# A graph kernel's loads and casts reordered: when SyncE issues its loads and stores, a semaphore for the one-hots, ScalarE's order

## The chip, the cores and the metric

The kernel runs on one core of one Trainium2 chip. The time is the device time of one execution in microseconds; the kernel before took 15358.32 us (median of three runs, 15350.19 to 15367.17). The hardware profile that is read below is of one execution that took 15406.5 us, with a span of 15404.6 us from its first to its last instruction.

Engines: TensorE (PE in the profile, its weight loads PEld), VectorE (DVE), ScalarE (ACT), GpSimd (POOL), SyncE (SP). A q behind an engine's name (SPq, ACTq) is its sequencer, which issues DMAs and waits.

## The reference

The input is a graph of 6250 nodes with 48 features and 200000 edges sorted by destination. A gated message pass is followed by four attention layers and one degree-normalised convolution. What matters here, cut from the reference:

```python
msg = gate * h[dst] * (cw * mj)[:, None]            # gate stage
agg = segment_sum(msg, src, N)
for i in range(4):                                   # layers
    score = (qi * kj).sum(-1) + 0.1 * (edge_attr * qi[:, :40]).sum(-1) + logm[dst]
    smax  = segment_max(score, src, N)
    es    = exp(minimum(score - smax[src], 20.0))
    denom = segment_sum(es, src, N)
    alpha = es / (denom[src] + 1e-10)
    aggi  = segment_sum(alpha[:, None] * m, src, N)
```

## The kernel before

Edges are packed into 456 groups of 512 (128 partitions, 4 edges each). Gathers from a block of 125 nodes and sums over it are matmuls with one-hot matrices: `oh` (edge by node) for sums and `ohT` (node by edge) for gathers. They are made once, stored in DRAM (`xohT_d`, `yohT_d`, `yoh_d`) and loaded again in each layer. `yoh_d` holds per group the one-hots and a second half, `far_off`, that is 0 where a one-hot is 1 and -1e30 elsewhere.

The stages in order: sorting the edges (until about 2700 us), the far ends of the first message pass, the gate stage, then four layers of a dense part, a far stage (456 groups) and a pair stage (228 pairs of groups), then the last convolution. Every engine has its program written out by hand as a loop body over steps; semaphores tie them. `run_steps` unrolls 8 slots (U), `run_pairs` 6 (R); `u` is the slot of step `i`. `sem_inc(held, 1)` after a wait carries no meaning for others.

*Gate stage.* SyncE's `body(i)` waits until slot `u` is free: three stores of step i-8 have landed (`slot_io`: `yoh_d` and `yohT_d` from ScalarE, `far_off` to `yoh_d` from SyncE), `g_vals` and `g_mult` of that step. It loads the records (L1307) and the block's table (`own<-ei_d`, L1308) and then calls `store(i-4)`: far_off (L1315, after `g_far`) and, after a wait for the accumulator `g_acc` (L1317), the accumulator (L1318). VectorE's `body(i)` makes the one-hots of step i+2 (L1083) and far_off (L1352), the weights of step i, and adds the sums of step i-1 to the accumulator (L1381).

*Pair stage.* The running maximum of the scores, `peaks`, is carried from pair to pair. For pair i the engines work in lock step, and what follows is in step i unless another is named. SyncE's `load` waits for `l_agg` of pair i-6 (the last reader of the slot), loads `ohT2` (L1662), two tables `own` (L1666) and `pair_oh` (L1667), all four counted on `y_in`, 64 in all; then `store(i-6)` of the accumulators (L1673). GpSimd gathers the far rows (L1733) and, for pair i-4 of its own count, forms `drop` (L1713), the remainder of the maximum (L1716), the exponent of the older sums' factor in `arg` (L1720) and the lowest part (L1721). TensorE: `flip_tops(i-1)` (L2065), `queries(i+1)` (L2055, waits for `y_in`, reads `ohT2` and `own`), `gather_max(i-2)` (L2074, reads `ohT2`), `sums(i-3)` (L2085, reads `pair_oh`). ScalarE: `high(i-2)` (L1956), `highs(i-3)` (L1983), `middle(i-2)` (L1960, after GpSimd's L1716), four masks (L1971, read the far_off half of `pair_oh` and the scores), `middles(i-3)` (L1988), four masks, `exps(i-2)` (L1976, 10 columns, the last two the factors of older sums). VectorE: products (L1797), `higher(i-1)` (L1808, reads all masks), `weigh(i-3)` (L1832, reads `es`), `highest(i-1)` (L1813), scores (L1803), `under(i-3)` (L1838), L1818, L1854, L1823, L1854, `lowest(i-3)` (L1843, reads what L1988 wrote), `shifted(i-2)` (L1828, writes `arg`).

Of the kernel before, what the change touches and what calls it, by code (L numbers as in the profile page):

```python
# [8 lines left out]
ALU = mybir.AluOpType  # L9
ACT = mybir.ActivationFunctionType  # L10
AX = mybir.AxisListType
ds = bass.ds
# [3 lines left out]
NP = N // NB  # L16
P = 128
J = 4
EG = P * J
UNITS = (E + NB * NB * (J - 1)) // J  # L20
NG = (UNITS + NB * (P - 1)) // P
NG += -NG % 8
PAD_UNIT = NG * P
U = 8
# [39 lines left out]
def before_step(per_step, i, u, slots=U):  # L64

    return per_step // slots * (i - u)
# [38 lines left out]
        return self.turn + self.at // R  # L105


def run_pairs(eng, body):

    rounds = (PAIRS - 1) // R  # L110
    for i in range(R):
        body(Pair(0, i), i)
    with eng.Fori(1, rounds) as t:
        for u in range(R):
            body(Pair(t, u), u)
    for i in range(rounds * R, PAIRS):
        body(Pair(0, i), i % R)


def after_pair(per_step, l, i):  # L120

    return per_step * (PAIRS // R * l + i.round()) + per_step
# [14 lines left out]
def at_least(i, k):  # L137

    return fixed(i) is None or fixed(i) >= k
# [12 lines left out]
def build(nc, x, src, dst, ea, weight, z, mult, Wq, gq, bq, Wk, gk, bk, Wm, Wu, go, bo,  # L152
          F1W, F1b, F2W, F2b, gn, bn, emb, adapt, W1, b1, out):
    ctx = ExitStack()
    with ctx:
# [6 lines left out]
        def sem(name):  # L162
            return ctx.enter_context(nc.semaphore(name))
# [279 lines left out]
        with nc.Block() as block:  # L443
# [156 lines left out]
            def _(v):  # L600
# [16 lines left out]
                v.memset(eps[:, :], 1.0e-5)  # L617
                v.memset(half_pi[:, :], 3.141592653589793 / 2.0)
                for s in range(R):
                    v.memset(arg[s][:, :], 0.0)  # L620
                v.memset(acc_t[:, :], 0.0)
                v.memset(blk_row[:, 0:1], -1.0)
                v.wait_ge(consts, 11)
# [479 lines left out]
        def of_block(table, b, width):  # L1103

            return table[ds(b, 1), :, 0:width].rearrange("a p c -> p (a c)")
# [189 lines left out]
        with nc.Block() as block:  # L1295
            @block.sync
            def _(sp):
                def body(i, u):
                    if at_least(i, U):
                        sp.wait_ge(slot_io[u], before_step(48, i, u) + before_step(32, NG, 0))  # L1300
                        sp.sem_inc(held, 1)
                        sp.wait_ge(g_vals, i - U + 1)
                        sp.sem_inc(held, 1)
                        sp.wait_ge(g_mult, i - U + 1)
                        sp.sem_inc(held, 1)
                    b = block_of(sp, 0, i)
                    sp.dma_start(rec_f[u], of_group(rec_g, i)).then_inc(rec_in[u], 16)  # L1307
                    sp.dma_start(own[u][:, 0:PARTS * EMB], of_block(ei_d, b, PARTS * EMB)).then_inc(rec_in[u], 16)  # L1308
                    if at_least(i, 4):
                        store(i - 4, (u - 4) % U)  # L1310

                def store(i, u):
                    sp.wait_ge(g_far, i + 1)
                    sp.sem_inc(held, 1)
                    sp.dma_start(yoh_d[ds(i, 1), :, EG:2 * EG].rearrange("a p c -> p (a c)"), far_off[u]).then_inc(slot_io[u], 16)  # L1315
                    sp.wait_ge(g_acc, i + 1)
                    sp.sem_inc(held, 1)  # L1317
                    sp.dma_start(of_group(acc_d, i), acc[u]).then_inc(stored[u], 16)  # L1318
                for s in range(U):
                    sp.sem_inc(stored[s], 16)  # L1320
                run_steps(sp, body, NG)
                for i in range(NG - 4, NG):
                    store(i, i % U)
                for u in range(U):
                    sp.wait_ge(stored[u], SUMMED)
                sums_of_blocks(sp, 0, 0, NB // 2, a_sums)
# [181 lines left out]
        n_tab = sem("n_tab")  # L1508
        n_out = sem("n_out")
        a_agg = sem("a_agg")  # L1510
        l_high = s_turn
        l_rem = s_pick
        l_mid = s_silu
# [96 lines left out]
        with nc.Block() as block:  # L1610
            @block.sync
            def _(sp):
                with sp.Fori(0, LAYERS) as l:
# [43 lines left out]

                    def load(i, u):
                        if at_least(i, R):
                            sp.wait_ge(l_agg, i + base - R + 1)  # L1660
                            sp.sem_inc(held, 1)
                        sp.dma_start(ohT2[u].rearrange("p (a n) -> p a n", a=G),  # L1662
                                     yohT_d[ds(i * G, G), :, :].rearrange("a p n -> p a n")).then_inc(y_in[u], 16)
                        for g in range(G):
                            b = block_of(sp, 0, i * G + g)
                            sp.dma_start(own[u][:, g * PARTS * QW:(g + 1) * PARTS * QW], of_block(own_d, b, PARTS * QW)).then_inc(y_in[u], 16)  # L1666
                        sp.dma_start(pair_oh[u].rearrange("p (a n) -> p a n", a=G),  # L1667
                                     yoh_d[ds(i * G, G), :, :].rearrange("a p n -> p a n")).then_inc(y_in[u], 16)

                    def store(i, u):  # L1670
                        sp.wait_ge(l_acc, G * (i + base + 1))
# [3 lines left out]

                    def body(i, u):
                        load(i, u)
                        if at_least(i, R):
                            store(i - R, u)
                    run_pairs(sp, body)  # L1680
                    for i in range(PAIRS - R, PAIRS):
                        store(Pair(0, i), i % R)
                    for u in range(R):
                        sp.wait_ge(kept[u], SUMMED + before_pair(16, l, Pair(0, PAIRS)))
# [5 lines left out]
            def _(pool):  # L1690
                with pool.Fori(0, LAYERS) as l:
# [17 lines left out]
                    def parted(i, u):  # L1709
                        s = u % 2  # L1710
                        pool.wait_ge(l_max, MAXES * (i + base) + 2)
                        pool.sem_inc(held, 1)
                        pool.tensor_tensor(drop[s][:, :], peaks[0:NP, ds(i * G, G)], fresh[0:NP, ds(i * G, G)], ALU.add)  # L1713
                        pool.wait_ge(l_high, i + base + 1 + CHAIN)
                        pool.sem_inc(held, 1)
                        pool.tensor_tensor(below_hi[s][:, :], peaks[0:NP, ds(i * G + 1, G)], parts[s][:, :, 0],  # L1716
                                           ALU.subtract).then_inc(l_rem, 1)
                        pool.wait_ge(l_mid, i + base + 1 + CHAIN)
                        pool.sem_inc(held, 1)
                        pool.tensor_tensor(arg[u][0:NP, GJ:GJ + G], drop[s][:, :], peaks[0:NP, ds(i * G + 1, G)], ALU.subtract)  # L1720
                        pool.tensor_tensor(parts[s][:, :, 2], below_hi[s][:, :], parts[s][:, :, 1],  # L1721
                                           ALU.subtract).then_inc(l_low, 1)

# [194 lines left out]
            def _(act):  # L1918
                with act.Fori(0, LAYERS) as l:
# [42 lines left out]
                    def mask(i, u, js):  # L1962
                        s = u % 2
                        if js[0] == 0:
                            act.wait_ge(l_score, i + base + 1)
                            act.wait_ge(y_in[u], KEYED[u] + after_pair(64, l, i))
                            if at_least(i, 2):
                                act.wait_ge(l_top, i + base - 1)
                            act.sem_inc(held, 1)
                        for j in js:  # L1970
                            act.activation(masked[s][:, j, :], pair_hots[u][:, 1, j // J, j % J, :], ACT.Identity,  # L1971
                                           bias=score[u][:, j:j + 1]).then_inc(l_mask, 1)

                    def exps(i, u):
                        act.wait_ge(l_arg, i + base + 1)
                        act.activation(es[u][:, :], arg[u][:, :], ACT.Exp).then_inc(l_es, 1)  # L1976

                    def highs(i, u):
                        s = u % 2
# [10 lines left out]
                    def step(i, u, now, two, three_):  # L1990
                        b, c = (u - 2) % R, (u - 3) % R
                        if two:
                            high(i - 2, b)
                        if three_:
                            highs(i - 3, c)
                        if two:
                            middle(i - 2, b)
                        if now:
                            mask(i, u, range(0, J))
                        if three_:  # L2000
                            middles(i - 3, c)
                        if now:
                            mask(i, u, range(J, GJ))
                        if two:
                            exps(i - 2, b)
                    run_pairs(act, lambda i, u: step(i, u, True, at_least(i, 2), at_least(i, 3)))
# [12 lines left out]
            def _(pe):  # L2019
                with pe.Fori(0, LAYERS) as l:  # L2020
# [24 lines left out]
                    pe.wait_ge(x_done, l + 1)  # L2045

                    def queries(i, u):
                        pe.wait_ge(y_in[u], KEYED[u] + after_pair(64, l, i))
                        if at_least(i, 2):
                            pe.wait_ge(l_prod, i + base - 1)  # L2050
                        pe.sem_inc(held, 1)
                        for j in range(GJ):
                            for k in range(PARTS):
                                at = (j // J * PARTS + k) * QW
                                mm = pe.matmul(own_bank[u % 2][:, j * QW:(j + 1) * QW], ohT2[u][0:NP, j * P:(j + 1) * P],  # L2055
                                               own[u][0:NP, at:at + QW], start=(k == 0), stop=(k == PARTS - 1))
                        mm.then_inc(l_own, 1)
# [323 lines left out]
```

## Time and profile before

| | busy us | share of the span |
|---|---|---|
| TensorE matmul | 9337.5 | 61% |
| VectorE | 9759.7 | 63% |
| ScalarE | 6233.6 | 40% |
| GpSimd | 8357.2 | 54% |
| span of the profiled execution | 15404.6 | |
| its time / median of three runs | 15406.5 / 15358.32 | |

Busy time leaves out DMA-issuing and semaphore instructions, so SyncE has no busy time; its waits have their own view. Times are us from the span's start. A row of the timeline gives start, length, engine, line, operation, output<-input and count; in brackets stands how long the engine was idle before and what released it. A windows row gives the stretch and its length, then the busy us of PE, PEld, DVE, ACT and POOL with their instructions, the granted TensorE clock, the DMA share and GB/s. A row of the waits reads: who waited, for whom, us in total, times, longest. When a wait is for several semaphores, the one that came last is named.

### The profile page before, as it was taken

What the parts mean: (1) busy time and instruction counts of PE and PEld (TensorE: products, weight loads), DVE (VectorE), ACT (ScalarE), POOL (GpSimd) and SP (SyncE); (2) the same over time, 40 slices, a digit from 0 to 9 for tenths busy, and PEclk for the clock granted to TensorE, in tenths of its full rate; (3) what the DMA queues carried; (4) which work ended last, traced back from release to release, by engine and by line L of the source; (5) the groups of instructions that cost most, each with busy time, mean ns of one, the idle gap of its engine ahead of it and who ended that gap; (6) DMA issues with size and microseconds to landing.
All of it is one profiled execution on the core that took longest, in us unless ns stands there. A gap on an engine that the chain in (4) does not pass through costs nothing. (4 is left out here: it accounts for less than half of the span.)

```text
span 15404.6 us, 517229 instructions
## 1 busy us (share of the span) xinstructions
PE 9337.5 (61%) x128847; PEld 7756.7 (50%) x128847; DVE 9759.7 (63%) x34746; ACT 6233.6 (40%) x20389; POOL 8357.2 (54%) x11661
## 2 busy tenths in 40 slices
PE   2288887665666646666556566466665566664543
PEld 1155554555666645555545555455555455553333
DVE  5766666666666662488742788525886438884566
ACT  0133333333333322466622666324665226663321
POOL 2377777443222217666547566276664466663775
PEclk7555555555555557655567555575555665555555
DMA  7244444998666649988779888599886898884976
GB/s 238 56 118 118 118 118 111 300 298 228 190 190 190 190 115 365 312 238 233 211 218 371 234 239 232 133 371 297 238 239 184 261 355 235 235 235 122 255 163 111
DMA packets 3504824, 3336.37 MB, mean 217 GB/s; under 512 B 1395956, under 2 KB 3019872, under 8 KB 3504340
## 3 DMA queue, kind: packets, MB, share of 16 engines
q1 hardware_dynamic: 2452813, 1800.50, 41.0%
q0 software_dynamic: 344288, 824.24, 20.2%
q10 hardware_dynamic: 707488, 708.92, 13.4%
q8 instruction: 98, 1.61, 0.0%
q14 instruction: 137, 1.11, 0.0%
HBM read 2288.89 MB, written 1043.04 MB: 216 GB/s over the span
## 5 line engine op out<-in xcount | busy, mean ns | idle before, releaser
L1699 POOL DMA_INDIRECT own<-far_d,idx x1824 | 1724.3, 945 | 1482.9 <-issue 1064.7
L1065 POOL DMA_INDIRECT rec_d<-rec,idx x1564 | 1554.4, 994 | 708.4 <-issue 476.7
L1971 ACT ACTIVATE meta<-big_a,score 128x128 f32<-128x128 bf16 x4864 | 1543.8, 388 | 229.1 <-DVE score L1803 227.8
L1733 POOL DMA_INDIRECT tab<-xrow_d,idx x1216 | 1173.5, 965 | 506.9 <-issue 402.8
L2065 PE MATMUL p_mT<-ident,meta 128*128 128x128 f32 x1824 | 623.6, 445 | 1106.7 <-DVE meta L1813 1106.7
L1337 POOL DMA_INDIRECT tab<-xrow_d,idx x456 | 432.0, 947 | 1478.6 <-DVE idx L1392 1425.4
L1479 PE MATMUL p_agg<-work,meta 128*128 128x49 f32 x3648 | 872.4, 414 | 588.0 <-DVE acc L1381 437.5
L1095 PE MATMUL p_t<-own,hots 125*128 125x98 bf16 x10944 | 843.3, 248 | 559.5 <-DMA own<-far_d,idx 217.8
L1479 PEld LDWEIGHTS p_agg<-work,meta 128*128 128x128 f32 x3648 | 812.0, 328 | 623.9 <-issue 623.9
L1095 PEld LDWEIGHTS p_t<-own,hots 125*128 125x128 bf16 x10944 | 723.3, 121 | 667.0 <-issue 659.9
L1083 DVE TENSOR_SCALAR hots<-row_iota,rec 128x128 bf16<-128x128 bf16 x3648 | 683.3, 262 | 510.2 <-DMA own<-ei_d 484.6
L1983 ACT ACTIVATE rec<-work 128x392 bf16<-128x392 f32 x912 | 483.2, 530 | 1072.6 <-DVE work L1832 1072.6
L1720 POOL TENSOR_TENSOR arg<-drop,peaks 125x2 f32<-125x2 f32 x912 | 426.4, 468 | 873.1 <-ACT parts L1960 873.1
L1780 DVE SCALAR_TENSOR_TENSOR tab<-rec,p_t 128x160 f32<-128x160 f32 x912 | 293.8, 322 | 944.6 <-PE p_t L1095 813.7
L1095 PE MATMUL p_agg<-own,hots 125*128 125x98 bf16 (+1 forms) x8208 | 647.7, 252 | 384.2 <-DMA own<-far_d 158.4
L2065 PEld LDWEIGHTS p_mT<-ident,meta 128*128 128x128 f32 x1824 | 263.5, 204 | 1225.0 <-issue 1208.8
L1095 PE MATMUL p_mg<-own,hots 125*128 125x98 bf16 (+1 forms) x8208 | 645.1, 251 | 366.9 <-DMA own<-far_d 157.4
L1971 ACT ACTIVATE meta<-hots,score 128x128 f32<-128x128 bf16 x2432 | 771.2, 388 | 168.8 <-DVE score L1803 168.3
L1095 PEld LDWEIGHTS p_agg<-own,hots 125*128 125x128 bf16 x8208 | 545.6, 125 | 483.2 <-issue 478.6
L1843 DVE TENSOR_TENSOR rec<-work,rec 128x392 bf16<-128x392 f32 x912 | 517.2, 567 | 422.0 <-ACT rec L1988 416.0
L1095 PEld LDWEIGHTS p_mg<-own,hots 125*128 125x128 bf16 x8208 | 544.3, 125 | 463.3 <-issue 459.5
L854 DVE SCALAR_TENSOR_TENSOR hots<-row_out,tab,below 128x128 bf16<-128x128 f32 (+3 forms) x1564 | 767.1, 545 | 0.0
(366 smaller groups left out, 27885.1 us busy)
## 6 DMA issues: line engine op xcount, KB each, us to landing
xrow_d<-tab ACTq DMA_DIRECT2D x1824, 196.0 KB
big_a<-yoh_d SPq DMA_DIRECT2D x608, 512.0 KB
hots<-xohT_d SPq DMA_DIRECT2D x1824, 128.0 KB
hots<-yohT_d SPq DMA_DIRECT2D x608, 256.0 KB
hots<-yoh_d SPq DMA_DIRECT2D x304, 512.0 KB
rec<-xea_d SPq DMA_DIRECT2D x1824, 80.0 KB
row_out<-keyT_d SPq DMA_DIRECT2D x391, 256.0 KB
rec<-rec_d SPq DMA_DIRECT2D x456, 182.0 KB
```

The lines of the kernel that those rows point to most:

```text
L854: ins = v.scalar_tensor_tensor(out=equal(s, j)[0:w, :, 0:w], in0=keyT[u % KR][0:w, 0:j + 1, 0:w], scalar=keys[0:w, ds(i * J + j, 1)], in1= ...
L1065: pool.indirect_dma_start(out=rec_d[:, :], out_offset=bass.IndirectOffsetOnAxis(ap=idx[u][0:w, j:j + 1], axis=0), in_=rec_w[u][0:w, j, :], ...
L1083: ins = v.tensor_scalar(place[:, j, :], row_iota[:, :], tile[:, j, col:col + 1], None, ALU.is_equal)
L1095: mm = pe.matmul(bank[:, j * width:(j + 1) * width], hotT[0:NP, j * P:(j + 1) * P], table[0:NP, k * width:(k + 1) * width], start=(k == 0) ...
L1337: pool.indirect_dma_start(out=row_f[u][:, 0:J * GW], out_offset=None, in_=xgate_d[:, :], in_offset=bass.IndirectOffsetOnAxis(ap=idx[u][:, ...
L1479: mm = pe.matmul(p_agg[:, 0:VW], ohf[u % S][:, j, :], gvals[u % 2][:, j, :], start=(j == 0), stop=(j == J - 1))
L1699: pool.indirect_dma_start(out=own[u][:, :], out_offset=None, in_=far_rows, in_offset=bass.IndirectOffsetOnAxis(ap=idx[u][:, 2:3], axis=0)) ...
L1733: pool.indirect_dma_start(out=pair_f[u][:, g * J * KW:(g + 1) * J * KW], out_offset=None, in_=xrow_d[:, :], in_offset=bass.IndirectOffsetO ...
L1843: v.tensor_tensor(v3[s][:, 2], frest[s], v3[s][:, 1], ALU.subtract).then_inc(l_v3, 1)
L1971: act.activation(masked[s][:, j, :], pair_hots[u][:, 1, j // J, j % J, :], ACT.Identity, bias=score[u][:, j:j + 1]).then_inc(l_mask, 1)
L1983: act.activation(v3[s][:, 0], fvals[s], ACT.Copy).then_inc(l_vhi, 1)
L2065: mm = pe.transpose(p_mT[s][:, g * P:(g + 1) * P], tops[s][:, g, :], ident[:, :])
```

## The change

SyncE's `store` in the gate stage goes from four steps back to seven (U-1). In the pair stage the one-hots get their own semaphore `y_hot` and are loaded in a call of their own one body later, still after `l_agg`; the first part of `load` waits for `l_mg` (gather_max) in place of `l_agg`, and the accumulator stores go from six bodies back to eight. SyncE's loop has two unrolled turns ahead of it, not one. ScalarE runs `middle` before `highs` and splits its masks 2 + 6, not 4 + 4. GpSimd's L1720 goes; ScalarE forms the factor with one exponential per group, exp(drop - peaks), and the large exponential covers 8 columns.

```diff
-def run_pairs(eng, body):
+def run_pairs(eng, body, first=1):
     rounds = (PAIRS - 1) // R
-    for i in range(R):
-        body(Pair(0, i), i)
-    with eng.Fori(1, rounds) as t:
+    for i in range(first * R):
+        body(Pair(0, i), i % R)
+    with eng.Fori(first, rounds) as t:
...
-                    v.memset(arg[s][:, :], 0.0)
+                    v.memset(es[s][:, :], 1.0)
...
-                    if at_least(i, 4):
-                        store(i - 4, (u - 4) % U)
+                    if at_least(i, U - 1):
+                        store(i - U + 1, (u + 1) % U)
...
+        y_hot = slot_io
+        HOT = before_step(80, NG, 0)
...
                     def load(i, u):
                         if at_least(i, R):
-                            sp.wait_ge(l_agg, i + base - R + 1)
+                            sp.wait_ge(l_mg, i + base - R + 1)
                             sp.sem_inc(held, 1)
...
+                    def load_hots(i, u):
+                        if at_least(i, R):
+                            sp.wait_ge(l_agg, i + base - R + 1)
+                            sp.sem_inc(held, 1)
                         sp.dma_start(pair_oh[u].rearrange("p (a n) -> p a n", a=G),
-                                     yoh_d[ds(i * G, G), :, :].rearrange("a p n -> p a n")).then_inc(y_in[u], 16)
+                                     yoh_d[ds(i * G, G), :, :].rearrange("a p n -> p a n")).then_inc(y_hot[u], 16)
...
                         load(i, u)
-                        if at_least(i, R):
-                            store(i - R, u)
-                    run_pairs(sp, body)
+                        if at_least(i, 1):
+                            load_hots(i - 1, (u - 1) % R)
+                        if at_least(i, R + 2):
+                            store(i - R - 2, (u - 2) % R)
+                    run_pairs(sp, body, 2)
+                    load_hots(Pair(0, PAIRS - 1), (PAIRS - 1) % R)
...
-                        pool.tensor_tensor(arg[u][0:NP, GJ:GJ + G], drop[s][:, :], peaks[0:NP, ds(i * G + 1, G)], ALU.subtract)
...
-                            act.wait_ge(y_in[u], KEYED[u] + after_pair(64, l, i))
+                            act.wait_ge(y_hot[u], HOT + after_pair(16, l, i))
...
                         act.wait_ge(l_arg, i + base + 1)
-                        act.activation(es[u][:, :], arg[u][:, :], ACT.Exp).then_inc(l_es, 1)
+                        act.sem_inc(held, 1)
+                        for g in range(G):
+                            act.activation(es[u][0:NP, GJ + g:GJ + g + 1], peaks[0:NP, ds(i * G + (1 + g), 1)], ACT.Exp,
+                                           bias=drop[u % 2][:, g:g + 1], scale=-1.0)
+                        act.activation(es[u][:, 0:GJ], arg[u][:, 0:GJ], ACT.Exp).then_inc(l_es, 1)
...
                             high(i - 2, b)
+                            middle(i - 2, b)
                         if three_:
                             highs(i - 3, c)
-                        if two:
-                            middle(i - 2, b)
                         if now:
-                            mask(i, u, range(0, J))
+                            mask(i, u, range(0, 2))
                         if three_:
                             middles(i - 3, c)
                         if now:
-                            mask(i, u, range(J, GJ))
+                            mask(i, u, range(2, GJ))
...
-                        pe.wait_ge(y_in[u], KEYED[u] + after_pair(64, l, i))
+                        pe.wait_ge(y_in[u], KEYED[u] + after_pair(48, l, i))
```

## Rows read from the trace of the kernel before

**Rows 1.** Windows of gate and first pair stage: busy us, PEclk, DMA share, GB/s.

```profile
...
3679.00:5595.00 1916.00, 1243.51 (x10944) 1182.11 (x10944) 1302.18 (x5920) 659.12 (x1824) 432.01 (x456) 0.50 0.66 189
6388.00:7684.00 1296.00, 802.26 (x16872) 703.71 (x16872) 1034.51 (x2736) 861.28 (x2965) 804.63 (x1596) 0.50 0.81 231
```

**Rows 2.** One line's instructions, pair stage: ns min/median/max, first, last start.

```profile
...
L1808 DVE TENSOR_TENSOR meta<-meta x161: 682/691/693, 6601.4 to 7494.6; 128x512 f32<-128x512 f32 x161
```

**Rows 3.** Timeline, all engines, pair stage, undisturbed steps.

```profile
...
6900.43 0.68 DVE L1808 TENSOR_TENSOR meta<-meta 128x512 f32<-128x512 f32 x1
...
6905.49 0.69 DVE L1808 TENSOR_TENSOR meta<-meta 128x512 f32<-128x512 f32 x1
...
6906.10 0.56 DVE L1832 SCALAR_TENSOR_TENSOR work<-es,rec 128x392 f32<-128x392 f32 x1
...
6907.50 0.48 POOL L1720 TENSOR_TENSOR arg<-drop,peaks 125x2 f32<-125x2 f32 x1 [0.80 <-ACT parts L1960]
6907.66 1.28 ACT L1971 ACTIVATE meta<-big_a,score 128x128 f32<-128x128 bf16 x4 [0.34 <-DVE score L1803]
...
6908.84 0.51 ACT L1988 ACTIVATE rec<-work 128x392 bf16<-128x392 f32 x1
...
6909.26 1.26 ACT L1971 ACTIVATE meta<-big_a,score 128x128 f32<-128x128 bf16 x4
...
6910.43 0.20 ACT L1976 ACTIVATE es<-arg 128x10 f32<-128x10 f32 x1
...
6910.65 0.69 DVE L1808 TENSOR_TENSOR meta<-meta 128x512 f32<-128x512 f32 x1
```

**Rows 4.** Waits of all engines, pair stage, 6600 to 7500 us.

```profile
...
DVE rec L1843 <- ACT rec L1988: 72.6, 160, 0.5
...
PE p_x L2055 <- DMA big_a<-yoh_d: 22.7, 17, 2.0
...
PE p_x L2055 <- DMA hots<-yoh_d: 12.0, 11, 1.4
```

**Rows 5.** Timeline, pair stage: one-hot load issued, queries that waited for it.

```profile
...
6909.40 0.38 SPq L1667 DMA_DIRECT2D big_a<-yoh_d  x1
...
6914.27 1.16 PE L2055 MATMUL p_own<-own,big_b 125*128 125x49 bf16 x24 [1.29 <-DMA big_a<-yoh_d]
```

**Rows 6.** Gate stage: line L1381, SyncE's waits, SyncE's issues in one step.

```profile
...
L1381 DVE SCALAR_TENSOR_TENSOR acc<-acc,keep,p_agg x334: 255/259/263, 4003.3 to 5398.8; 128x49 f32<-128x49 f32 x167
...
SPq L1317 <- DVE acc L1381: 271.4, 296, 1.9
...
4991.16 0.35 SPq L1315 DMA_DIRECT2D yoh_d<-big_a  x1
4991.95 0.35 SPq L1318 DMA_DIRECT2D acc_d<-acc  x1
4993.67 0.35 SPq L1307 DMA_DIRECT2D rec<-rec_d  x1
```

**Rows 7.** Waits of SyncE's queue, pair stage, 6600 to 7500 us.

```profile
...
SPq L1661 <- PE p_t L2085: 85.0, 81, 1.9
SPq L1661 <- PE p_agg L2085: 61.9, 80, 1.6
```

**Rows 8.** Timelines: gate stage's first step, its loop, end of a far stage.

```profile
...
3679.93 0.35 SPq L1308 DMA_DIRECT2D own<-ei_d  x1
...
3682.12 0.74 DVE L1083 TENSOR_SCALAR hots<-row_iota,rec 128x128 bf16<-128x128 bf16 x4 [3.17 <-DMA own<-ei_d]
...
4606.10 0.35 SPq L1308 DMA_DIRECT2D own<-ei_d  x1
...
4609.03 0.74 DVE L1083 TENSOR_SCALAR hots<-row_iota,rec 128x128 bf16<-128x128 bf16 x4 [1.16 <-DMA own<-ei_d]
...
6385.21 0.88 ACTq L1936 DMA_DIRECT2D xrow_d<-tab  x2
6387.86 0.39 SPq L1662 DMA_DIRECT2D hots<-yohT_d  x1
```

More of the change, by code:

```diff
@@ L1321, in _ @@
                 run_steps(sp, body, NG)
-                for i in range(NG - 4, NG):
+                for i in range(NG - U + 1, NG):
                     store(i, i % U)
@@ L1677, in body @@
                         load(i, u)
-                        if at_least(i, R):
-                            store(i - R, u)
-                    run_pairs(sp, body)
-                    for i in range(PAIRS - R, PAIRS):
+                        if at_least(i, 1):
[4 more added lines that the diff above has]
+                    load_hots(Pair(0, PAIRS - 1), (PAIRS - 1) % R)
+                    for i in range(PAIRS - R - 2, PAIRS):
                         store(Pair(0, i), i % R)
```

## The prediction

> **What bounds the kernel now.** I first split the span by stage. Two stages are touched: the gate stage (1916 us) and the pair stage, once per layer, 1296 to 1300 us each, the first of the four shown [rows 1]. In neither is an engine full: in the first pair stage VectorE is busy 1034.51 of 1296 us, ScalarE 861.28, TensorE 802.26, and the DMA share is 0.81. So what counts is what each step waits for.
>
> In the pair stage the operation on L1808 runs once per pair: 161 starts from 6601.4 to 7494.6 make (7494.6 - 6601.4) / 160 = 5.58 us a pair [rows 2]. In a step that DMA does not disturb, L1808 starts at 6905.49 and again at 6910.65, 5.16 us later [rows 3]; the step before took 5.06. The waits say where the rest goes: TensorE waits before its query matmuls (L2055) for the one-hot loads in four rows, the first 22.7 and the last 12.0 us, 76.5 us together over 161 pairs, 0.48 us a pair [rows 4]. That is 5.58 less 5.10. A disturbed step shows it singly: the one-hots were issued by SyncE at 6909.40 and the queries began at 6914.27, 1.29 us late [rows 5]. The queries do not read those one-hots; they wait because one semaphore counts four transfers.
>
> What sets the 5.1 us of an undisturbed step? The chain in [rows 3]: maximum L1808 at 6905.49, weighing L1832 at 6906.10, scores (L1803, two instructions later), masks from 6907.66, cast L1988 at 6908.84, masks again from 6909.26 for 1.26 us, to 6910.52; the next L1808 starts at 6910.65. It is a circle through VectorE and ScalarE. Beside it VectorE waits 72.6 / 161 = 0.45 us a pair for L1988 before its last subtraction [rows 4]. That wait is not on the circle: L1808 would still wait for the last mask.
>
> In the gate stage L1381 runs once per step: (5398.8 - 4003.3) / 333 = 4.19 us [rows 6]. VectorE waits for DMA before its one-hots; the load in question is issued only after SyncE has waited for the accumulator of four steps back, 271.4 us in 334 steps, 0.81 us each [rows 6]. SyncE's own unblocked work is thus 4.19 - 0.81 = 3.38 us a step.
>
> **The change, part by part.**
>
> *Pair stage, loads.* A slot's transposed one-hots and own table are now loaded when gather_max has read the slot (PE step i-4), no longer when sums has (step i-3), and the queries count only these 48. Their issue moves from one step and a few us ahead of the queries to more than two steps ahead. The plain one-hots are issued in the next body, after the next pair's loads; the reader is the mask, about three 5.1 us steps after the release, less 2 us. In [rows 5] the old issue to use took 4.87 us; before it SyncE needs at most its whole body (4.92 us, below), so 9.8 us are needed and 3 x 5.1 - 2 = 13.3 there. The 0.48 us goes. What is late next is the mask circle at 5.06 to 5.16. Gain (5.58 - 5.10) x 912 = 440 us; between 5.06 and 5.30, 475 and 255 us.
>
> *SyncE's queue.* The split adds one wait and one count a pair. SyncE's unblocked body is 5.58 - (85.0 + 61.9) / 161 = 4.67 us [rows 7]. A gap with a wait in it is 4991.95 - 4991.16 - 0.35 = 0.44 us [rows 6], part of which is there without a wait: so +0.1 to +0.44, I take 0.25, 4.92 us. That is still under 5.10, at the upper end 5.11. The accumulator stores go two bodies later; nobody needs them sooner than four.
>
> *ScalarE.* Two one-column exponentials a pair are added, 0.2 us each by the 0.20 us of the exponential in [rows 3], 912 x 0.4 = 365 us of work. They follow the last mask, so the exponentials end at about 6910.63 + 0.4 = 6911.03 where L1832 starts 0.61 us after L1808, at about 6911.26: hidden with 0.2 us to spare, and if the cover went it would cost up to 0.2 x 912 = 180 us. middle before highs: it waits for GpSimd's L1716, which may push highs by 0 to 0.3 us; behind it stand highs and the masks, but the masks wait for the scores longer than that. Masks 2 + 6 in place of 4 + 4: L1988 ends 0.64 us earlier and the 0.45 us wait of VectorE disappears, off the circle: zero. The circle keeps eight masks and one cast.
>
> *GpSimd.* It loses L1720, 0.48 us a pair [rows 3], not on the circle: zero. Memsets of es for arg: zero.
>
> *Gate stage.* The stores move from four steps back to seven back, so SyncE no longer waits for the accumulator. But load i+1 waits until all stores of step i-7 have landed, and the far_off store of step i-7 is now issued in body i, right before. The old slack of three steps becomes none: every body waits for one store's whole round trip. Its length: far_off issue to accumulator issue 0.79 us and that issue 0.35, so the slot wait is reached 1.14 us after far_off [rows 6]; I take 1.0, since the accumulator wait inside the 0.79 will be long satisfied. The remaining 3.38 - 1.0 = 2.38 us of body follow. Step = L + 2.38, with L the landing time of far_off. The trace has no row for L. Near rows: the last 196 KB row store of a layer, issued about 6385.21 + 0.88 - 0.35 = 6385.74, had released SyncE before its load at 6387.86, with some 0.3 us of its own work between: 1.8 us on a quiet chip; 128 KB would be about 1.65 [rows 8]. Load: the own table was used 2.19 us after issue in the quiet first step and 2.93 us in the loop, 0.74 more [rows 8]. So L is 1.65 to 2.93 (the loaded load itself); I take 2.1, nearest the quiet store with part of the load. Step 4.48 in place of 4.19: 0.29 x 448 = +130 us, between (4.03 - 4.19) x 448 = -70 and (5.31 - 4.19) x 448 = +500 us.
>
> Here the Trainium skill (DMA: Bandwidth & Descriptors, Anatomy of one DMA) speaks against the change: a completion that must be confirmed by HBM costs most of a fixed 2.0 us, plus the bytes at 436 GB/s. For 128 KB this gives an estimate of L = 2.3 us and a gate stage 220 us longer. The trace's quiet store at 1.8 us is below that, its loaded table load at 2.93 above.
>
> **Sum.** On the profiled execution, 15404.6 - 440 + 130 = 15095 us. Its run took 15406.5 us, 48 above the median of the three runs, so 15047 us, taken as 15050.
>
> **The rivals.**
> 1. *The store round trip takes it all back* (slower). Place: SyncE's slot wait in the gate stage. It decides from L = 2.8 us, where (2.8 + 2.38 - 4.19) x 448 = 444 us cancels the pair stage. Against: 1.8 us quiet. For: 2.93 us of the loaded load, with 256 KB of ScalarE's stores and the gather in flight at the same time. At L = 3.1: +578 - 440, about 15500 us. Chance 0.12.
> 2. *The pair stage stays tied to transfers or SyncE.* Denser steps ask for 5.58 / 5.10 x 0.81 = 0.89 of the DMA engines; if the one-hots or the row gathers then come late, or SyncE's body grows over the circle, a pair takes 5.35: -210 + 130, 15280 us. For: SyncE is at 4.92 of 5.10. Against: undisturbed steps run at that rate already. Chance 0.12.
> 3. *The store wait hides.* If far_off lands within about 1.2 us, the gate stage falls to what VectorE and TensorE need: VectorE is busy 1302.18 / 456 = 2.86 us a step [rows 1], with its short gaps and its exchange with TensorE an estimated 3.5 us: -310 - 440, 14610 us. Against: no store or load in the trace landed so fast. Chance 0.07.
> 4. *The change does not do what it says in the pair stage*: the queries still wait, for the own table behind other transfers, and the pair stays at 5.58. Then only +130: 15490 us. Chance 0.04.
>
> **Chances.** Forecast 0.65, centre 15050, own range 14950 to 15230. With two tenths left out, mainly rivals 1, 3 and 4, and the gate stage's bounds taken in, the range is 14800 to 15330. This kernel can be told from no change from about 0.2% on, 31 us. Faster by more: 0.65 + 0.08 of rival 2 + 0.07, and 0.01 of rival 1 = 0.81; within: 0.07; slower: 0.12.
>
> **What would show it.** Right: L1808 at 5.05 to 5.15 us a pair, no DMA wait before L2055, the L1988 wait of VectorE under 0.1 us, exponentials done before L1832 wants them. In the gate stage SyncE's accumulator wait gone, a wait of SyncE for the yoh_d store in its place, L1381 at about 4.5 us. Wrong: L1381 at 3.5 (rival 3) or over 5.2 (rival 1); L1808 waiting for es; masks waiting for the one-hots; SyncE without idle time in the pair stage (rival 2).

## The result and the profile after

The changed kernel took 15213.45 us (median of four runs, 15204.86 to 15221.73) against 15362.11 us before: a ratio of 0.9904, 95% interval 0.9887 to 0.9921. A second comparison, on another chip and in five rounds, gave 15221.32 against 15387.49 us, 0.9895 (0.988 to 0.991). So it is faster by 149 and 166 us, where 312 were forecast: the sign was right, the size about half.

The windows of the changed kernel, each cut at the first load of a stage and at the first load of the block sums that follow it (columns as in [rows 1]):

```profile
3680.00:5799.00 2119.00, 1277.08 (x10944) 1187.34 (x10944) 1289.32 (x5924) 659.03 (x1824) 431.13 (x456) 0.50 0.61 171
6588.00:7787.00 1199.00, 793.67 (x16872) 724.87 (x16872) 1045.42 (x2736) 931.02 (x3421) 751.72 (x1368) 0.50 0.85 250
8586.00:9785.00 1199.00, 794.06 (x16872) 725.23 (x16872) 1044.14 (x2736) 931.04 (x3421) 750.04 (x1368) 0.50 0.85 250
10582.00:11781.00 1199.00, 793.97 (x16872) 725.09 (x16872) 1043.84 (x2736) 931.11 (x3421) 749.95 (x1368) 0.50 0.85 250
12580.00:13778.00 1198.00, 794.00 (x16872) 725.13 (x16872) 1044.52 (x2736) 931.09 (x3421) 748.73 (x1368) 0.50 0.85 250
```

The gate stage, with nearly the same busy times as in [rows 1], is 2119 - 1916 = 203 us longer. The first pair stage is 97 us shorter; all four together went from 1296.6 + 1299.3 + 1290.2 + 1297.6 = 5184 us to 4795 us, 389 us less, cut in the same way. Net -186 us. (The two profiled spans differ by 201.5 us; the rest is small differences elsewhere, and the profiled execution of before lay 44 us above its median.)

The pair stage's chain in the timeline of the changed kernel, two steps; the lines moved by 9 to 13, so L1817 is the maximum (L1808 before), L1841 the weighing, L1980 the masks, L2001 the cast (L1988 before), L1987 and L1989 the exponentials:

```profile
7100.75 0.71 DVE L1817 TENSOR_TENSOR meta<-meta 128x512 f32<-128x512 f32 x1 [0.22 <-ACT meta L1980]
...
7101.38 0.55 DVE L1841 SCALAR_TENSOR_TENSOR work<-es,rec 128x392 f32<-128x392 f32 x1
...
7102.02 0.21 ACT L1969 ACTIVATE parts<-below_hi 125x2 bf16<-125x2 f32 x1 [0.74 <-POOL below_hi L1726]
7102.13 0.51 ACT L1996 ACTIVATE rec<-work 128x392 bf16<-128x392 f32 x1
7102.19 0.55 DVE L1812 TENSOR_REDUCE score<-meta 128x8 f32<-128x392 f32 x1
...
7102.93 0.69 ACT L1980 ACTIVATE meta<-big_a,score 128x128 f32<-128x128 bf16 x2 [0.29 <-DVE score L1812]
...
7103.53 0.51 ACT L2001 ACTIVATE rec<-work 128x392 bf16<-128x392 f32 x1
...
7103.95 1.85 ACT L1980 ACTIVATE meta<-big_a,score 128x128 f32<-128x128 bf16 x6
...
7105.71 0.46 ACT L1987 ACTIVATE es<-peaks,drop 125x1 f32 x2
...
7105.83 0.71 DVE L1817 TENSOR_TENSOR meta<-meta 128x512 f32<-128x512 f32 x1 [0.23 <-ACT meta L1980]
...
7106.08 0.19 ACT L1989 ACTIVATE es<-arg 128x8 f32<-128x8 f32 x1
...
7106.47 0.55 DVE L1841 SCALAR_TENSOR_TENSOR work<-es,tab 128x392 f32<-128x392 f32 x1
```

One step is 7105.83 - 7100.75 = 5.08 us. VectorE's only pause in it is 0.23 us for the last mask. The exponentials end at 7106.27, 0.20 us before the weighing at 7106.47, as forecast. The waits over 6800 to 7700 us (first SyncE's, then all engines') have no row of TensorE waiting for a one-hot or a table load and none of VectorE waiting for the cast on L2001:

```profile
SPq L1663 <- PE p_mg L2086: 62.7, 142, 1.2
```

```profile
...
ACT meta L1980 <- DVE score L1812: 54.0, 170, 0.5
...
DVE meta L1817 <- ACT meta L1980: 33.4, 146, 0.3
```

L1817 starts 175 times from 6802.1 to 7699.1, a step of 897.0 / 174 = 5.155 us, against 5.58 [rows 2]. SyncE waits 62.7 / 175 = 0.36 us a pair, so its body is 4.80 us. The DMA share is 0.85 over a stage.

In the gate stage, SyncE's waits over 4000 to 5400 us (in place of L1317 in [rows 6]), the waits of all engines, and a step of the timeline:

```profile
SPq L1301 <- DMA yoh_d<-big_a: 414.0, 299, 2.6
```

```profile
...
DVE hots L1083 <- DMA own<-ei_d: 471.5, 301, 2.4
```

```profile
...
4600.44 0.35 SPq L1315 DMA_DIRECT2D yoh_d<-big_a  x1
...
4601.05 0.35 SPq L1318 DMA_DIRECT2D acc_d<-acc  x1
...
4603.92 0.35 SPq L1307 DMA_DIRECT2D rec<-rec_d  x1
...
4604.45 0.35 SPq L1308 DMA_DIRECT2D own<-ei_d  x1
...
4607.32 0.74 DVE L1083 TENSOR_SCALAR hots<-row_iota,rec 128x128 bf16<-128x128 bf16 x4 [1.51 <-DMA own<-ei_d]
```

The wait for the accumulator is gone and one for the far_off store stands in its place, 414.0 / 300 = 1.38 us a step where the old one took 0.81. L1381 runs 300 times from 4004.4 to 5398.1: 1393.7 / 299 = 4.66 us, against 4.19. VectorE's row names the table load as what it waited for, and so does 4607.32; yet SyncE issued its loads later: the records' load follows the accumulator store by 4603.92 - 4601.05 = 2.87 us, where it is 4993.67 - 4991.95 = 1.72 us in [rows 6]. A releaser row names the last link; the cause was one engine further back.

### The profile page after: what moved, and what is told of

It reads as the page before. It is cut to its first block and busy times, and to the rows that moved or that the text cites. A ratio compares the mean times of both kernels' runs of the same rounds, so it can differ in the third digit from the quotient of the medians.

```text
span 15203.1 us, 520804 instructions
## 1 busy us (share of the span) xinstructions
PE 9348.0 (61%) x128847; PEld 7857.0 (52%) x128847; DVE 9786.9 (64%) x34746; ACT 6512.8 (43%) x22213; POOL 8138.5 (54%) x10749
## 5 line engine op out<-in xcount | busy, mean ns | idle before, releaser
L1980 ACT ACTIVATE meta<-big_a,score 128x128 f32<-128x128 bf16 x4864 | 1544.2, 388 | 174.5 <-DVE score L1812 173.5
L1742 POOL DMA_INDIRECT tab<-xrow_d,idx x1216 | 1208.0, 993 | 484.8 <-POOL idx L1717 275.1
L1337 POOL DMA_INDIRECT tab<-xrow_d,idx x456 | 431.1, 945 | 1677.4 <-DVE idx L1392 1625.1
L1980 ACT ACTIVATE meta<-hots,score 128x128 f32<-128x128 bf16 x2432 | 771.1, 388 | 169.0 <-DVE score L1812 105.4
L1950 ACT ACTIVATE tab<-p_t 128x232 f32<-128x232 f32 x912 | 332.7, 365 | 1052.6 <-DVE tab L1789 959.0
L1817 DVE TENSOR_TENSOR meta<-meta 128x512 f32<-128x512 f32 x912 | 638.3, 700 | 188.9 <-ACT meta L1980 188.9
L1173 POOL DMA_INDIRECT rec<-rec_d,idx x456 | 432.7, 949 | 543.8 <-DVE meta L1189 350.0
```

The source lines that it names most:

```text
L1173: pool.indirect_dma_start(out=rec_f[u], out_offset=None, in_=rec_u, in_offset=bass.IndirectOffsetOnAxis(ap=idx[u][:, 0:1], axis=0)).then_i ...
L1337: pool.indirect_dma_start(out=row_f[u][:, 0:J * GW], out_offset=None, in_=xgate_d[:, :], in_offset=bass.IndirectOffsetOnAxis(ap=idx[u][:, ...
L1742: pool.indirect_dma_start(out=pair_f[u][:, g * J * KW:(g + 1) * J * KW], out_offset=None, in_=xrow_d[:, :], in_offset=bass.IndirectOffsetO ...
L1817: v.tensor_tensor(four[:, :, 0:2, :], four[:, :, 0:2, :], four[:, :, 2:4, :], ALU.max).then_inc(l_two, 1)
```

## The experiments

Each ratio is to the kernel before on the same chip in the same job; stages are cut as above. Absolute times of different jobs are not compared, since the kernel before itself took 15418.14, 15352.55 and 15387.49 us in the three jobs.

**1. The gate stage's stores back at four steps, all else as changed.**

```diff
-                    if at_least(i, U - 1):
-                        store(i - U + 1, (u + 1) % U)
+                    if at_least(i, 4):
+                        store(i - 4, (u - 4) % U)
...
```

> The changed kernel with the gate stage's stores back at four steps; all else as changed. Theory (the store's round trip stands before each load: 4.66 us a step against 4.19): the gate stage returns to about 1916 us from 2119, SyncE's wait for the yoh_d store goes and the one for the accumulator returns, the pair stages stay at 1199 us; total 15213 - 203 = 15010 us. Rival (the gate stage lost time to something else of the change, such as a different start of the stage): it stays over 2050 us and the total near 15210.

Measured 15036.57 against 15418.14 us, 0.9753 (0.9736 to 0.9769). Its windows:

```profile
3688.00:5608.00 1920.00, 1244.66 (x10944) 1182.59 (x10944) 1303.97 (x5920) 659.35 (x1824) 432.37 (x456) 0.50 0.66 189
6400.00:7600.00 1200.00, 793.75 (x16872) 725.00 (x16872) 1045.80 (x2736) 931.02 (x3421) 753.59 (x1368) 0.50 0.88 250
```

and SyncE's waits in the gate stage:

```profile
SPq L1317 <- DVE acc L1381: 276.0, 290, 2.0
```

The gate stage is back at 1920 us, the pair stage unchanged. The loss goes with the distance of the gate stage's stores alone.

**2. The gate part alone, on the kernel before.** The same edit the other way round.

> The kernel before with the gate stage's stores seven steps back, nothing else. Theory: the gate stage goes from 1916 to about 2119 us, pair stages stay at 1296 us, total 15362 + 203 = 15565 us. Rival (the part is harmless alone and loses only beside the rest): total within 30 us of 15362.

Measured 15627.53 against 15418.14 us, 1.0138 (1.0122 to 1.0155): slower by 209 us, with a gate stage of 2133 us. The losing half of the change is thus separate from the winning one, and its 209 us agree with the 203 of the first profile's window.

**3. far_off four steps back, the accumulator seven.**

```diff
+                    if at_least(i, 4):
+                        store_far(i - 4, (u - 4) % U)
                     if at_least(i, U - 1):
                         store(i - U + 1, (u + 1) % U)
 
-                def store(i, u):
+                def store_far(i, u):
                     sp.wait_ge(g_far, i + 1)
                     sp.sem_inc(held, 1)
                     sp.dma_start(yoh_d[ds(i, 1), :, EG:2 * EG].rearrange("a p c -> p (a c)"), far_off[u]).then_inc(slot_io[u], 16)
+
+                def store(i, u):
                     sp.wait_ge(g_acc, i + 1)
...
```

> The changed kernel with the two stores of the gate stage parted: far_off four steps back, the accumulator seven. Neither wait is then late: far_off has three steps to land, the accumulator was made three steps ago. Theory: both waits of SyncE vanish, the step falls to what VectorE and TensorE need, an estimated 3.5 us by VectorE's 2.86 us busy and its exchange with TensorE: gate stage about 1600 us, total 15213 - 520 = 14690 us. Rival (loads land too late whatever SyncE does, as the 471.5 us of VectorE's wait for the table in 300 steps may suggest): the step stays at 4.1 us or more and the total at 14970 or more.

Measured 14674.0 against 15418.14 us, 0.9519 (0.9503 to 0.9535). Its gate window, and the waits over 4000 to 5000 us:

```profile
3681.00:5236.00 1555.00, 1214.41 (x10944) 1176.79 (x10944) 1294.34 (x5920) 657.80 (x1824) 434.41 (x456) 0.50 0.87 233
```

```profile
...
PE p_agg L1485 <- DVE acc L1387: 201.0, 282, 1.5
DVE hots L1083 <- DMA own<-ei_d: 57.2, 105, 1.4
```

SyncE has no wait left in its view, and the step is (4996.5 - 4002.0) / 292 = 3.41 us. TensorE's sums still wait 201.0 / 293 = 0.69 us a step for VectorE's accumulator; that this exchange sets the new step is likely but was not tried. The idea of the change was right for this stage; its distance was not.

**4. The pair stage's loads alone, on the kernel before.** SyncE's `load`, `load_hots` and `store` and the semaphore `y_hot` as changed; ScalarE, GpSimd and the gate stage as before.

> The kernel before with the pair stage's loads, their semaphore and SyncE's store order as changed; ScalarE, GpSimd and the gate stage as before. Theory (the one-hots' landing was the whole loss, the casts' order lies off the circle of masks): pair stages at about 1199 us each, VectorE waiting again about 0.45 us a pair for L1988's cast, total 15362 - 389 = 14973 us. Rival (the reordered casts carry part of the gain, since VectorE's wait for the cast is on the path once DMA is not): pair stages at 1240 us or more, total 15140 or more.

Measured 15015.8 against 15418.14 us, 0.9738 (0.9721 to 0.9754). Its first pair window and VectorE's groups over 6800 to 7500 us:

```profile
6395.00:7591.00 1196.00, 794.91 (x16872) 724.96 (x16872) 1027.89 (x2736) 847.32 (x2965) 809.27 (x1596) 0.50 0.90 251
```

```profile
L1818 DVE TENSOR_TENSOR meta<-meta 128x512 f32<-128x512 f32 x136 | 94.0, 691 | 5.2
L1853 DVE TENSOR_TENSOR rec<-work,rec 128x392 bf16<-128x392 f32 x136 | 77.1, 567 | 61.1 <-ACT rec L1998 61.1
```

SyncE's part gives the whole gain, 402 us. Its pieces, the earlier issue, the count of 48 in place of 64 and the later accumulator stores, were not tried apart. VectorE waits 61.1 / 136 = 0.45 us a pair for the cast here, as before the change, and the stage is none the longer for it: the wait is not on the circle, the chain of masks and maximum that repeats each step.

**5. The casts, exponentials and GpSimd's dropped subtraction alone.** The kernel before with ScalarE's and GpSimd's programs as changed.

> The kernel before with ScalarE's new order, the factor's own exponentials and GpSimd's dropped subtraction; all loads and stores as before. Theory (VectorE's wait for the cast lies off the circle of masks, and without the loads the stalled steps are set by DMA): pair stages at 1296 us within 10, total within 30 us of the kernel before. Rival (the shortened wait for the cast gives time by itself): 0.2 us a pair or more, total 180 us or more below it.

Measured 15277.73 against 15352.55 us, 0.9951 (0.9934 to 0.9968): 75 us faster, outside what I expected. The first pair stage took 1267 us where the kernel before has 1296. So with late loads the casts do give something. Among the 160 steps of [rows 2]'s stretch of the kernel before, 54 exceed 5.5 us with a mean of 6.44; here 72 of 164 do, with a mean of 5.83. In this kernel the waits are:

```profile
...
DVE arg L1829 <- PE p_mg L2078: 78.3, 99, 1.7
...
PE p_x L2059 <- DMA big_a<-yoh_d: 41.8, 48, 1.5
...
PE p_own L2059 <- DMA big_a<-yoh_d: 11.8, 22, 1.3
```

So the long steps are more in number but less long: it looks as if a late load now costs less of the chain behind it. That reading is argued, not shown, and which of the three edits does it was not tried.

**6. Seven masks for eight, on the changed kernel.**

```diff
-                        v.wait_ge(l_mask, GJ * (i + base + 1))
+                        v.wait_ge(l_mask, (GJ - 1) * (i + base + 1))
...
-                            mask(i, u, range(2, GJ))
+                            mask(i, u, range(2, GJ - 1))
```

It leaves out a mask that the maximum needs, so it does not compute what the reference does; it serves to measure alone.

> The changed kernel with the eighth mask of each pair left out (the last edge of each four in the second group enters the maximum unmasked), to shorten the circle by one mask of 0.32 us. Theory (the masks set the step; VectorE waits 0.23 us for the last one): the step falls from 5.155 us by that wait, to about 4.92 us, and no further since VectorE then has no idle time; pair stages 1145 us, total 200 us below the changed kernel. Rival (SyncE's body, 4.8 us, or transfers hold the step): it stays at 5.1 us.

Measured 14987.95 against 15352.55 us, 0.9761 (0.9742 to 0.9781), 1.4 points below the changed kernel's 0.9904. The first pair window and L1817 over 6800 to 7700 us:

```profile
6587.00:7733.00 1146.00, 794.02 (x16872) 725.37 (x16872) 1035.41 (x2736) 867.24 (x3193) 786.40 (x1368) 0.50 0.88 262
```

```profile
L1817 DVE TENSOR_TENSOR meta<-meta x183: 682/692/791, 6803.3 to 7698.3; 128x512 f32<-128x512 f32 x183
```

That is 895.0 / 182 = 4.918 us, the 4.92 expected: the step lost the 0.23 us wait and not the whole 0.32 us of a mask. The masks hold the step, and VectorE's own order is next, some 0.23 us behind: its waits no longer have a row for a mask. TensorE, SyncE and transfers, which now move 262 GB/s, allow the shorter step.

**7. Stores six steps back, on the changed kernel.**

```diff
-                    if at_least(i, U - 1):
-                        store(i - U + 1, (u + 1) % U)
+                    if at_least(i, 6):
+                        store(i - 6, (u + 2) % U)
...
```

> The changed kernel with the gate stage's stores six steps back, one less than changed. Each slot's far_off then has one whole body to land before the load that waits for it. Theory (what costs is that the last store before a load is the one it waits for, not the number of stores or their lateness): the wait of SyncE vanishes, the step is about 3.4 us as with far_off four and the accumulator seven back, gate stage about 1560 us, total 560 us below the changed kernel. Rival (late stores as such cost): between 4.0 and 4.66 us a step.

Measured 14639.12 against 15352.55 us, 0.9534 (0.9515 to 0.9553); in five rounds on another chip 14651.32 against 15387.49 us, 0.9523 (0.951 to 0.9536; run 10 below). The gate window is

```profile
3678.00:5229.00 1551.00, 1214.10 (x10944) 1177.04 (x10944) 1292.63 (x5920) 657.99 (x1824) 434.74 (x456) 0.50 0.86 234
```

and L1381 runs 295 times from 4003.3 to 4999.2, 3.39 us a step, with no wait of SyncE. One step of distance less saves 2119 - 1551 = 568 us. Late stores as such cost nothing: what costs is that the store seven steps back is the very one for which the next load waits.

**8. far_off seven back, but ahead of its body's loads.**

```diff
+                    if at_least(i, U - 1):
+                        store_far(i - U + 1, (u + 1) % U)
                     b = block_of(sp, 0, i)
                     sp.dma_start(rec_f[u], of_group(rec_g, i)).then_inc(rec_in[u], 16)
...
```

> The changed kernel with the gate stage's far_off store still seven steps back, but issued ahead of the two loads of its body, not behind them. SyncE's own body (about 2 us of issues and address work) then covers the landing of about 2.3 us almost wholly. Theory: a step of 3.4 to 3.6 us, gate stage 1560 to 1640 us, a wait of SyncE for the yoh_d store of 0.3 us a step or less. Rival (a store that shares the queue ahead of the loads delays the loads by its own 128 KB): 4.0 us or more.

Measured 14662.54 against 15352.55 us, 0.955 (0.953 to 0.9569). SyncE's waits over 4000 to 5000 us, and the gate window:

```profile
SPq L1301 <- DMA yoh_d<-big_a: 25.1, 67, 1.4
```

```profile
3675.00:5256.00 1581.00, 1214.56 (x10944) 1177.43 (x10944) 1295.99 (x5920) 658.62 (x1824) 435.86 (x456) 0.50 0.83 230
```

The wait is still there but falls from 1.38 us a step to 25.1 / 291 = 0.09 us. The same store at the same distance costs 30 us more than six steps back, and not 568, when SyncE's own work lies between it and the wait: in this trace the store's last semaphore increment comes about 2.7 us after its issue, and SyncE is through the slot wait about 2.8 us after it. The three remedies, distance, parting and order in the body, agree that the cost was the store's uncovered landing.

**9. The changed kernel again, five rounds.**

> The changed kernel itself, timed in five rounds beside the kernel before. By the stages of its profile (gate stage 203 us longer, four pair stages 389 us shorter) it should be about 186 us below the kernel before, a ratio of 0.988; the first comparison gave 0.9904 with an interval from 0.9887 to 0.9921. Theory (the profiles' stages give the true difference): 0.987 to 0.989. Rival (something outside these stages gave back 40 us or more): 0.990 or above.

Measured 0.9895 (0.988 to 0.991), just outside the 0.987 to 0.989 that I gave, but its interval holds 0.988. Its gate stage, cut at its own first loads, took

```profile
3679.00:5809.00 2130.00, 1278.61 (x10944) 1187.92 (x10944) 1288.47 (x5920) 659.50 (x1824) 430.51 (x456) 0.50 0.62 170
```

2130 us, 11 more than in the first profile, and its four pair stages 4798.5 us, 4 more. Against the profile of before that is 214 - 385 = -171 us, close to the timed -166: the theory had the gate stage too short.

**10. Stores six back, five rounds.**

> The changed kernel with the gate stage's stores six steps back, timed in five rounds: the casts as changed. Theory: 0.953 of the kernel before, as in two rounds.

Measured 14651.32 us, 0.9523 (0.951 to 0.9536).

**11. Loads as changed, stores six back, no casts.** Beside the kernel of 10 in the same job.

> The kernel before with the pair stage's loads as changed and the gate stage's stores six steps back; ScalarE's order, the exponentials and GpSimd's subtraction as before. It differs from the kernel with stores six back by the casts and exponentials alone. Theory (once the loads are early the step is set by the circle of masks, which the casts do not touch: 5.150 us with the loads alone, 5.157 us with both): equal within 15 us. Rival (the 75 us that the casts gave without the loads remain): 50 us or more slower than the kernel with the casts.

Measured 14638.2 against 15387.49 us, 0.9516 (0.9503 to 0.9529), 13 us below the kernel with the casts and within the 15 us given, with intervals that overlap. The two traces have the difference in the pair stages, 4784 against 4798 us for the four. So the 75 us of the casts do not add to the loads'; that both repair the same stall, which the loads remove, fits this and run 5. This version has fewer edits than the change and is 4.8% below the kernel before, where the change gives 1.0%.

## Why the prediction was wrong in size

- *What bounds the stages*: held. The late loads cost 5.58 - 5.155 = 0.43 us a pair (TensorE's waits of 0.48 us are not all lost by the step), and the masks, not VectorE's wait for the cast, set the undisturbed step (runs 4 and 6).
- *Pair stage, loads*: the mechanism held, the DMA waits are gone. The new step was set to 5.10 us; it is 5.155 us, so the gain is 389 and not 440 us. I had averaged two single steps, 5.06 and 5.16. The mean of all steps of before below 5.5 us in that stretch is 5.145; it could have been read.
- *SyncE's queue*: forecast 4.92 us for its body, measured 4.80. It does not bind.
- *ScalarE*: the exponentials are hidden with 0.20 us to spare, as worked out. That the casts are worth zero holds beside the loads (run 11) but not alone (run 5, 75 us), which the prediction did not see.
- *Gate stage*: this is the step that failed, by size. Direction and mechanism were those named: SyncE's accumulator wait gone, a wait for the far_off store in its place. But L, the far_off store's landing, was taken as 2.1 us, "nearest the quiet store with part of the load". SyncE's semaphore instructions in the changed kernel's trace (4000 to 5400 us) give it: 2.43 us on average from the issue of far_off until the slot wait is over, and 2.23 us from there to the next issue, together the step of 4.66 us. L was 0.33 us too small and the rest of the body, 2.38 us, 0.15 us too large, so that one error hid part of the other. The step grew by 0.47 us, 0.47 x 448 = 210 us against the 130 taken; the window has 203, run 2 has 209. The trace of before had no row for L, but its semaphore records had a nearer figure than the quiet store: its far_off stores took 2.8 us from issue to their last increment. The estimate by the Trainium skill (DMA: Bandwidth & Descriptors, Anatomy of one DMA) was L = 2.3 us and 220 us, and came nearer in time. The page gives its two terms for DMAs that GpSimd issues, and for the quiet 196 KB store of [rows 8] they make an estimate of 2.46 us. The trace agrees only in part: it has 2.43 us for far_off, issued by SyncE, and 1.94 us from issue to the end of SyncE's wait for the quiet store.
- *The sum*: 130 - 440 became 203 - 389, so -186 in place of -310. The two errors, 73 and 51 us, have the same sign. The timed difference was smaller still, -149 and -166 us. The first interval reaches from -121 to -174 us and does not hold -186, the second, to -185, only just fails to. Part is the gate stage's length, which varies (2119 us here, 2130 and 2133 in runs 9 and 2); for another part, the profiled execution of before may have had longer pair stages than its median. That was not measured. A sum of two terms of opposite sign magnifies such misses: 12% on the one and 56% on the other took 40% off it by the profiles, and about half by the times.
- *Rivals*: 1 (the round trip takes all back) was the right place; it took back 203 of 389 us. 3 (the wait hides) did not come, but what it described was one edit away: runs 3 and 7 reach 3.4 us a step, with a total near the 14610 us that it named, though the landing did not shorten to 1.2 us as it asked.

## What to carry to other kernels

When a store is deferred to keep a queue free, count where the slot that it frees is next waited for: with U slots, a store U-1 steps late is issued directly before the load that waits for it, and the whole landing stands in the chain of every step. Defer it one step less, or issue it ahead of the body's other work. And two edits that shorten the same steps need not add: time them apart and together before keeping both.

## What the runs showed that I had not expected

The gate stage's far_off store of 128 KB took 2.43 us from issue until its semaphore let SyncE go on, under a DMA share of 0.61, against 1.94 us for the quiet store of 196 KB. With the stores six steps back (run 7), at a share of 0.86, it took 3.2 us from issue to its last increment, and cost nothing, since nobody waited. Removing one wait let the gate stage move 234 GB/s at a DMA share of 0.86, where it had stood at 189 and 0.66: the load on the DMA engines was a result of SyncE's pace and not its cause. And casts that lie off the circle of an undisturbed step still gave 75 us where a third of the steps were disturbed.
